# y finished chunk by chunk, spills and reads interleaved, softmax and aggregation chain reordered

**Profile.** The page is one execution under the profiler, slowest core; times in us unless marked ns, Lnnn a source line. Parts: engine busy times, 40 slices in busy tenths (PEclk is TensorE's granted clock), DMA queues, the critical chain, the costliest instruction groups (busy, mean ns, idle before and its releaser), DMA issues.

```text
span 137.8 us, 1666 instructions
## 1 busy us (share of the span) xinstructions
PE 127.9 (93%) x624; PEld 105.6 (77%) x624; DVE 89.8 (65%) x144; ACT 52.0 (38%) x88; POOL 0.5 (0%) x6
## 2 busy tenths in 40 slices
PE   7999959999999956969999999989999999999992
PEld 7877839888898834748788888768887888898891
DVE  3546996996888379999931799999960203901231
ACT  4279208889654095244083960033000101500000
POOL 1000000000000000000000000000000000000000
DMA  3999999970399900633998000000061000000233
GB/s 134 324 338 359 399 432 390 424 305 2 79 210 249 226 2 0 145 84 68 339 244 184 2 0 0 0 0 0 5 234 71 0 0 0 0 0 5 76 122 107
DMA packets 14424, 19.14 MB, mean 139 GB/s; under 512 B 9137, under 2 KB 9809, under 8 KB 13521
## 3 DMA queue, kind: packets, MB, share of 16 engines
q1 hardware_dynamic: 14416, 19.04, 43.9%
HBM read 14.84 MB, written 4.19 MB: 138 GB/s over the span
## 4 chain that ended last, share of the span: by engine, by line
PE 69%; DVE 16%; issue 5%; DMA 5%; ACT 2%; SPq 1%; POOL 0%; DVEq 0%; POOLq 0%
PE bank L693 10%; PE bank L695 9%; PE bank L694 9%; PE bank L713 7%; PE bank L751 6%; PE bank L689 6%; PE bank L752 5%; PE bank L757 5%; DMA mask_sb<-spilled 5%; PE bank L686 3%; PE bank L709 3%; DVE w_lo L505 2%; DVE s_lo L549 2%; DVE cond_lo_sb L482 2%; DVE w_hi L499 2%
## 5 line engine op out<-in xcount | busy, mean ns | idle before, releaser
L751 PE MATMUL bank<-z_hi_sb,down_hi 128*128 128x512 f32 x32 | 12.8, 400 | 1.2 <-issue 1.2
L693 PE MATMUL bank<-s_hi,cond_hi_sb 128*128 128x512 f32 (+1 forms) x36 | 13.3, 369 | 0.5 <-DVE s_lo L549 0.5
L693 PE MATMUL bank<-z_hi_sb,ffn_hi 128*128 128x512 f32 (+1 forms) x36 | 13.4, 372 | 0.0
L695 PE MATMUL bank<-z_lo_sb,ffn_hi 128*128 128x512 f32 (+1 forms) x36 | 13.2, 367 | 0.0
L694 PE MATMUL bank<-s_hi,cond_lo_sb 128*128 128x512 f32 (+1 forms) x36 | 13.2, 366 | 0.0
L694 PE MATMUL bank<-z_hi_sb,ffn_lo 128*128 128x512 f32 (+1 forms) x36 | 13.2, 366 | 0.0
L695 PE MATMUL bank<-s_lo,cond_hi_sb 128*128 128x512 f32 (+1 forms) x36 | 13.2, 366 | 0.0
L752 PE MATMUL bank<-z_hi_sb,down_lo 128*128 128x512 f32 x32 | 12.5, 391 | 0.0
L553 DVE TENSOR_TENSOR x<-bank,x 128x512 f32<-128x512 f32 x7 | 4.6, 687 | 10.2 <-PE bank L695 10.2
L358 ACT CAST z_hi_sb<-mask_sb 128x512 fp32r<-128x512 f32 x8 | 5.0, 620 | 16.4 <-DVE mask_sb L510 16.4
L709 PEld LDWEIGHTS bank<-mix,x_sb 128*128 128x128 f32 x64 | 8.4, 192 | 0.4
(11 more groups left out here) (129 smaller groups left out, 256.7 us busy)
## 6 DMA issues: line engine op xcount, KB each, us to landing
x_sb<-in_x SPq DMA_DIRECT2D x8, 256.0 KB, 7.3
x<-in_x_t SPq DMA_DIRECT2D x2, 1024.0 KB, 10.5
spilled<-x SPq DMA_DIRECT2D x8, 256.0 KB, 3.0
x_sb<-spilled SPq DMA_DIRECT2D x8, 256.0 KB, 6.0
out<-x SPq DMA_DIRECT2D x7, 256.0 KB, 2.1
w_raw<-in_attn_w SPq DMA_DIRECT2D x4, 256.0 KB, 4.6
w_raw<-in_attn_w2t SPq DMA_DIRECT2D x4, 256.0 KB, 4.9
mask_sb<-in_mask SPq DMA_DIRECT2D x2, 512.0 KB, 7.2
```

What stands on the lines that cost most here:

```text
L693: pe.matmul(dst, lhs_hi, rhs_hi, start=first, stop=False)
L695: return pe.matmul(dst, lhs_hi, rhs_lo, start=False, stop=last)
L751: pe.matmul(h_ps[j][:, :], down_hi[:, q, cols], z_hi_sb[:, q, :], start=q == 0, stop=False)
```

**Timings so far.**

| | us |
|---|---|
| time, median of 3 runs | 138.36 (138.25 to 138.81) |
| profiled execution, own time | 139.56 |
| profiled execution, span | 137.8 |
| TensorE busy in the span | 127.9 (93%) |
| VectorE busy | 89.8 (65%) |
| ScalarE busy | 52.0 (38%) |
| DMA queue q1, share of 16 engines | 43.9% |

**Computes.**

```python
x = x + gelu(cond(x) @ ((w1 @ w2) * sparse_mask) + b2)     # _L0_attn_ref over _L0_cond_ref
x = x + ffn(conv(x))                                       # _L0_ffn_ref over _L0_cond2_ref

# cond:  att = softmax(mlp(embedding));  agg_w = einsum("bk,koi->boi", att, weight)
#        out = einsum("boi,bih->boh", agg_w, x) + (att @ bias_k)[:, :, None]
# conv:  9 taps along the length, 4 groups, plus c @ c_weight and a bias per channel
# ffn:   base = x @ W_org;  coeffs = softmax(x.mean(axis=1) @ Wq @ keys)
#        out = base + sum over 8 experts of coeffs * (x @ lora_down) @ lora_up
```

**Patch.**

- SyncE: wq is loaded ahead of ffn_w and x1(1); for group 0 the spills and the reads back are interleaved, and each chunk's edge read is issued ahead of its main read.
- TensorE: y(0) keeps its first 16 products over all chunks and then finishes chunk by chunk; the product with wq comes after the third chunk. The ctx products and the att_rows product are issued earlier. coef_on_rows goes from behind base(g, 0) into its middle. The waits for conv(0)'s weights move ahead of y_chunk(2), and conv(0) stays between the third and the fourth chunk of y(1).
- VectorE: the ctx add goes into the softmax chain, the aggregation chain ahead of the att_rows copy, lo_of_s ahead of lo_of_cond; two of four lora_down subtractions and sum_z(0) change places with residuals.
- ScalarE: the casts for the context weights, lora_down and ffn_w are spread among the Gelus.

```diff
...
 
-            def spills(g):
-                for n, c in enumerate(CHUNKS):
-                    sp.wait_ge(x1_ok, g * Q + n + 1)
-                    sp.dma_start(spilled[g, c].rearrange("i p n -> p i n"),
-                                 x1[:, g, c, :].rearrange("p (i n) -> p i n", i=PG)).then_inc(spill_ok[g][c], 16)
-
-            def regroup(g):
-                for c in CHUNKS:
-                    sp.wait_ge(spill_ok[g][c], 16)
-                    sp.dma_start(flat(main32)[c * ER:(c + 1) * ER, :],
-                                 spilled[g, c].rearrange("i (r m) n -> (i r) (m n)", r=RL)).then_inc(main_in, 16)
-                    if c == 0:
-                        sp.dma_start(flat(edge32)[ER:2 * ER, 0:(M - 1) * GB],
-                                     spilled[g, c].rearrange("i (r m) n -> (i r) (m n)", r=RL)[:, GB:M * GB]).then_inc(edge_in, 16)
-                    if c == Q - 1:
-                        sp.dma_start(flat(edge32)[0:ER, GB:M * GB],
-                                     spilled[g, c].rearrange("i (r m) n -> (i r) (m n)", r=RL)[:, 0:(M - 1) * GB]).then_inc(edge_in, 16)
+            def spill(g, n):
+                c = CHUNKS[n]
+                sp.wait_ge(x1_ok, g * Q + n + 1)
+                sp.dma_start(spilled[g, c].rearrange("i p n -> p i n"),
+                             x1[:, g, c, :].rearrange("p (i n) -> p i n", i=PG)).then_inc(spill_ok[g][c], 16)
+
+            def regroup(g, n):
+                c = CHUNKS[n]
+                there = spilled[g, c].rearrange("i (r m) n -> (i r) (m n)", r=RL)
+                sp.wait_ge(spill_ok[g][c], 16)
+                if c == 0:
+                    sp.dma_start(flat(edge32)[ER:2 * ER, 0:(M - 1) * GB], there[:, GB:M * GB]).then_inc(edge_in, 16)
+                if c == Q - 1:
+                    sp.dma_start(flat(edge32)[0:ER, GB:M * GB], there[:, 0:(M - 1) * GB]).then_inc(edge_in, 16)
+                sp.dma_start(flat(main32)[c * ER:(c + 1) * ER, :], there).then_inc(main_in, 16)
 
...
             load_x(1)
+            sp.wait_ge(s_masked, Q)
+            sp.dma_start(wq_sb, wq).then_inc(wq_in, 16)
             sp.wait_ge(w2_hi_ok, Q - 1)
...
             load_x1(1)
-            sp.wait_ge(s_masked, Q)
-            sp.dma_start(wq_sb, wq).then_inc(wq_in, 16)
-
-            spills(0)
+
+            spill(0, 0)
+            spill(0, 1)
             sp.wait_ge(cond_mm, Q)
             sp.wait_ge(edge_zero, 2)
-            regroup(0)
-            spills(1)
+            regroup(0, 0)
+            spill(0, 2)
+            spill(0, 3)
+            for n in range(1, Q):
+                regroup(0, n)
+
+            for n in range(Q):
+                spill(1, n)
             sp.wait_ge(down_hi_ok, Q)
...
             sp.wait_ge(edge_zero, 4)
-            regroup(1)
+            for n in range(Q):
+                regroup(1, n)
             store(0)
...
                 nc.scalar.copy(conv_hi[:, v, :], conv_raw[:, v, :]).then_inc(conv_hi_ok, 1)
+
+            def context_weights(rows, src):
+                for g in range(NG):
+                    nc.scalar.copy(edge_w2[rows, g], src[rows, g, :].bitcast(F32).rearrange("p (g o) -> p g o", g=GROUPS).unsqueeze(2)
+                                   .broadcast_to([ER, GROUPS, RP, PG])).then_inc(ctx_w_ok, 1)
+
+            act.wait_ge(ctx_step, 3)
+            context_weights(slice(2 * ER, 3 * ER), ctx_hi)
+            gelu(0, 0)
+            context_weights(slice(3 * ER, P), ctx_lo)
+            gelu(0, 1)
             act.wait_ge(const_in, 16)
...
                            cpart("onehot", P, 2 * ER).unsqueeze(1).broadcast_to([P - 2 * ER, M * GROUPS, BG])).then_inc(onehot_ok, 1)
-            act.wait_ge(ctx_step, 3)
-            for rows, src in ((slice(2 * ER, 3 * ER), ctx_hi), (slice(3 * ER, P), ctx_lo)):
-                for g in range(NG):
-                    nc.scalar.copy(edge_w2[rows, g], src[rows, g, :].bitcast(F32).rearrange("p (g o) -> p g o", g=GROUPS).unsqueeze(2)
-                                   .broadcast_to([ER, GROUPS, RP, PG])).then_inc(ctx_w_ok, 1)
-            act.wait_ge(down_in, 16)
-            hi_of_weight(down_raw, down_hi, down_hi_ok, range(Q))
-            gelu(0, 0)
+            gelu(0, 2)
             act.wait_ge(keys_mm, 1)
             nc.scalar.copy(folded_keys[:, :, :], keys_ps.rearrange("p (q e) -> p q e", q=Q)).then_inc(keys_ok, 1)
-            for n in range(1, Q):
-                gelu(0, n)
+            gelu(0, 3)
+            act.wait_ge(down_in, 16)
+            hi_of_weight(down_raw, down_hi, down_hi_ok, (0, 1))
             act.wait_ge(ffn_in, 16)
...
                 hi_of_cond(1, q)
-            hi_of_weight(ffn_raw, ffn_hi, ffn_hi_ok, (0, 1))
             hi_of_edge(0)
             hi_of_main(0)
+            hi_of_weight(down_raw, down_hi, down_hi_ok, (2, 3))
             gelu(1, 0)
             gelu(1, 1)
+            hi_of_weight(ffn_raw, ffn_hi, ffn_hi_ok, (0, 1))
             gelu(1, 2)
...
                 hi_of_z(0, grp)
+            hi_of_weight(ffn_raw, ffn_hi, ffn_hi_ok, (2, 3))
             gelu(1, 3)
-            hi_of_weight(ffn_raw, ffn_hi, ffn_hi_ok, (2, 3))
             act.wait_ge(up_in, 16)
...
             nc.vector.tensor_scalar(logits[:, :], logits[:, :], att_max[:, 0:1], None, ALU.subtract).then_inc(soft, 1)
+            dve.wait_ge(ctx_mm, 1)
+            nc.vector.tensor_tensor(ctx32[:, :, :], ctx_ps.rearrange("p (g o) -> p g o", g=NG),
+                                    part("ctx_bias").unsqueeze(1).broadcast_to([P, NG, C]), ALU.add).then_inc(ctx_step, 1)
             dve.wait_ge(att_exp_ok, 1)
...
             lo_of_w(2)
-            dve.wait_ge(att_mm, 1)
-            nc.vector.tensor_copy(att_rows[:, :, :], att_rows_ps.rearrange("p (t k) -> p t k", t=NT)).then_inc(att_rows_ok, 1)
-            lo_of_w(3)
             dve.wait_ge(bias_k_in, 16)
...
             nc.vector.tensor_tensor(agg_parts[B:2 * B, :], agg[:, :], agg_parts[0:B, :].bitcast(F32), ALU.subtract).then_inc(agg_step, 1)
+            dve.wait_ge(att_mm, 1)
+            nc.vector.tensor_copy(att_rows[:, :, :], att_rows_ps.rearrange("p (t k) -> p t k", t=NT)).then_inc(att_rows_ok, 1)
+            lo_of_w(3)
             dve.wait_ge(agg_step, 4)
...
             mix_group(0)
-            dve.wait_ge(ctx_mm, 1)
-            nc.vector.tensor_tensor(ctx32[:, :, :], ctx_ps.rearrange("p (g o) -> p g o", g=NG),
-                                    part("ctx_bias").unsqueeze(1).broadcast_to([P, NG, C]), ALU.add).then_inc(ctx_step, 1)
             dve.wait_ge(mix_ok, 1)
...
             for q in range(Q):
+                lo_of_s(q)
+            for q in range(Q):
                 lo_of_cond(0, q)
-            for q in range(Q):
-                lo_of_s(q)
             dve.wait_ge(ctx_step, 1)
...
             mix_group(1)
+            residual(0, 0)
             bias_group(1)
+            residual(0, 1)
             dve.wait_ge(conv_hi_ok, 2)
-            residual(0, 0)
             nc.vector.tensor_tensor(conv_lo[:, :], conv_raw[:, 0, :], conv_hi[:, 0, :].bitcast(F32), ALU.subtract).then_inc(conv_lo_ok, 1)
-            residual(0, 1)
+            residual(0, 2)
+            dve.wait_ge(keys_mm, 1)
+            zero_edges()
+            residual(0, 3)
             for g in range(NG):
...
                                         conv_hi[0:2 * ER, 1, :].bitcast(F32), ALU.subtract).then_inc(conv_lo_ok, 1)
-                residual(0, g + 2)
-            dve.wait_ge(keys_mm, 1)
-            zero_edges()
             for q in range(Q):
                 lo_of_cond(1, q)
-            lo_of_weight(down_raw, down_hi, down_lo, down_hi_ok, down_ok, range(Q))
+            lo_of_weight(down_raw, down_hi, down_lo, down_hi_ok, down_ok, (0, 1))
             second_edge(0)
...
             lo_of_main(0)
-            for n in range(Q - 1):
-                residual(1, n)
+            residual(1, 0)
+            residual(1, 1)
+            lo_of_weight(down_raw, down_hi, down_lo, down_hi_ok, down_ok, (2, 3))
+            residual(1, 2)
             transpose_z(0, 0)
...
             lo_of_z(0, 3)
+            sum_z(0)
             residual(1, 3)
-            sum_z(0)
             dve.wait_ge(z_hi, GROUPS)
...
                 for q in range(Q):
+                    if c == 0 and q == 2:
+                        coef_on_rows(g)
                     mm = three(out_ps[c][:, :], ffn_hi[:, q, cols], ffn_lo[:, q, cols], z_hi_sb[:, q, :], z_lo_sb[:, q, :], q == 0, False)
...
                     pe.matmul(logits_ps, h2[:, :], part("w2"), start=True, stop=True).then_inc(mlp_mm, 1)
-            pe.wait_ge(w1_lo_ok, 2)
-            for q in range(Q):
-                s_kind(w1_lo, w2_hi, 1, q)
-            pe.wait_ge(w2_lo_ok, 2)
-            for q in range(Q):
-                s_kind(w1_hi, w2_lo, 1, q)
             pe.wait_ge(emb_ok, 2)
...
             mm.then_inc(ctx_mm, 1)
+            pe.wait_ge(w1_lo_ok, 2)
+            for q in range(Q):
+                s_kind(w1_lo, w2_hi, 1, q)
```

(35 more changed lines are left out.)

**Outcome.** Slower: a run takes 2.4% more time than it did.

The changed kernel takes 141.64 us (median of 4, 141.15 to 142.63), beside 138.31 us of the kernel before in the same runs; the ratio is 1.0243, with a 95% interval of 1.0174 to 1.0312. The profiled execution took 142.63 us, its span is 140.8 us. A ratio compares only executions within 1.5% of the fastest of their kernel, so it can differ a little from the quotient of the medians printed beside it.

The account below looks back on a forecast made before the run. TensorE was taken to bound the kernel, busy 127.9 of 137.8 us, so only waits could be won; 1.4 us from the coefficients' placement and 0.5 us before delta(0) gave about 1.9 us, so 136.5 us, range 135.2 to 137.7.

Parts of the forecast that it names:

- The wait before cond(0): TensorE's 1.6 us wait shrinks by about 1 us, as the ctx add leaves the way and aggregation fills a VectorE hole.
- the edges land near 43.5: Group 0's edges read back, before conv(0), land near 43.5 instead of 47.93 us, coming from the first two chunks.
- the wait of 3.1 us before conv(0): TensorE's 3.1 us wait for the edges read back should go, as they land earlier.
- the head start: After conv(0), where TensorE takes up z: about 3.5 us earlier, most of it given back later.
- a little longer: TensorE's wait for z after conv(0), lengthened by two more VectorE subtractions before the transposes; no separate size given.
- the router's coefficients are ready near 73.7: Coefficients ready as before, as the late last-chunk residual and spill hold up lora_up, its cast and the router's Exp.
- placed in the middle: Coefficients taken inside base(0, 0) rather than after it: gains 1.4 us, about half of VectorE's 2.94 us wait.
- some 3 us: TensorE, now early, must wait this long for the router's coefficients inside base(0, 0).
- the 0.5 us wait before delta(0): TensorE's 0.5 us wait before delta(0) also goes, as VectorE scales h earlier.
- The prediction's own way to a slower time: Edges only 2 us earlier, coefficients near 76.2, remaining base work later, about 139.4 us; slower by over 0.5% had chance 0.08.

**Why the prediction was wrong.**

The prediction was 136.5 us, 1.9 us faster than before; measured were 141.64 us, slower. **The main cause is that the router's coefficients of group 0 came 3.3 us late, at 77.0 instead of 73.7 us, at a place where TensorE now asks for them 1.4 us of products earlier than before.** With the residual alone put back ahead of the reduction, which brings them to 72.8 us, the ratio to the kernel before fell from 1.0243 to 0.9981; with the Exp alone moved ahead of the cast of lora_up, which brings them to 69.1 us, to 0.9985. In a kernel with unused products put into TensorE's two waits they came 2.0 us later still, at 79.0, as the load before them took longer, and it took 143.6 us, 2.0 us more.

- **The wait before cond(0) shrinks by about 1 us, the edges land near 43.5, the wait of 3.1 us before conv(0) goes.** Right, the edges within 0.9 us. TensorE starts cond(0) 1.4 us earlier (19.31 for 20.68), the edges land at 44.35, conv(0) starts 3.6 us earlier (49.46 for 53.03).
- **"I put the head start there at about 3.5 us"**, there being where TensorE takes up z, the result of the convolution of group 0. Mis-sized: it was 1.7 us (the last z cast ends at 60.26 for 61.97). Of the 3.6 us by which conv(0) starts earlier, VectorE lost 0.56 us waiting for a Gelu that ScalarE now starts behind two lora_down casts, and 1.29 us on two lora_down subtractions now placed between the main parts and the transposes. Both were in the diff; only the second was in the sum, as "a little longer".
- **"So the router's coefficients are ready near 73.7, as before."** This is the step that failed. The delay of the residual behind the 3.7 us reduction should have been made up by the head start; with 1.7 us of that, lora_up was issued 1.85 us later than before. And the load itself took 6.94 instead of 5.5 us, a term that the prediction did not have: in the order before, the reduction ended 3.1 us after the load was issued, and with the zeroing of the edges behind it kept the reads back for group 1 until 3.7 us behind the load; now it ends ahead of the load, and these 1.5 MB are issued 0.7 us behind it. With the reads alone held until lora_up had landed, the load took 5.6 us, and the ratio was 1.0022. Together that is 1.85 + 1.45 = 3.3 us in this pair of traces; the load's own time was not steady in the changed order, 5.6 to 9.0 us.
- **"placed in the middle, about half of that, 1.4 us, is the gain"**, that being the 2.94 us for which VectorE waited until TensorE, behind all of base(0, 0), took the coefficients. The sign was wrong with late coefficients: the product of group 0 with them was at 77.05 instead of 76.30 us, and six products more (1.4 us) were left behind it. TensorE waited 2.1 us for them; the "some 3 us" of the prediction would have been 2.3 by its own numbers (the middle of base(0, 0) at 74.9 less 3.5, the coefficients at 73.7). With that placement alone undone, the ratio was 1.0062.
- **The clock was not in the sum.** From about 78.0 us, some 0.9 us after TensorE took up work behind the wait for the coefficients (2.1 us), its granted clock was 0.50 for about 3.4 us: eight products took 3.4 us, for which 1.8 are enough at full clock. No edit took this term away by itself, but two traces without it give its size. From the product with the coefficients to delta(0), the first of group 0's products with lora_up, the changed kernel took 16.3 us; with the reads held, and in the kernel before with only the residual and this product moved, the same work took 14.7 us at full clock. So it is about 1.6 us. Behind the wait for z (3.1 us) the clock also fell, but what that cost, some 1.5 us, was hidden, as TensorE still had to wait for the coefficients. A kernel with unused products in both waits kept the clock full behind the first and took 143.6 us. The Trainium skill's page "TensorE: Matmul & The Clock Gate", section "HAM oscillation — how this bites in real kernels", describes a kernel in which each wait for a transfer is long enough for the next tile of its loop to start at half rate. The trace agrees in that a fall followed both of these waits, though 0.5 to 0.9 us into the work. It did not follow others: behind a wait of 3.1 us in the profiled execution of the kernel before, and of 3.5 us in one run, the clock stayed full.

The sum by the two traces: the product with the coefficients 0.75 us later, 1.4 us of products more behind it, 1.6 us of half clock, and the 0.5 us wait before delta(0) gone; 3.2 us by that, while delta(0) starts at 93.4 instead of 90.3 us, 3.1 us later. From there on the kernels go alike (span 140.8 for 137.8).

That even without the late coefficients the kernel is only as fast as before, and not 1.9 us faster, can be read from the trace of the kernel with the Exp alone moved: the head start at z is 1.8 us, the half clock behind the 3.2 us wait for z takes some 1.5 us of it back, the 0.5 us wait before delta(0) is gone, and delta(0) starts at 89.34 us, 0.9 us earlier than before. One execution with the residual back had the full clock throughout and took 136.71 us, where the median of its ten was 138.63. That is one execution, and no run isolates this second loss. Nor does a fall always cost time: 19 of 25 later executions of the kernel before had a mean clock of 0.987 or 0.988, as one such fall gives, and they took no longer (median 138.2 us) than the other six, at 0.997 or more (138.9). Where it fell in them no trace shows.

The prediction's own way to a slower time had the right path, late coefficients inside base(0, 0), at 76.2 us and 139.4 us, but not the right trigger: it was to come from edges that land only 2 us earlier, and they landed 3.6 us earlier. Half of the head start was lost behind conv(0) instead. It also lacked the slower load and the half clock.

**What to carry to other kernels.**

Before an operation is moved behind a long one, list what is issued on its completion on every queue, and follow that to the place where the bounding engine asks for it; here a residual of 0.7 us released a spill, the load behind it in one issue list, the cast behind that and the Exp behind that. A bounding engine, the one whose work sets the time, should ask for a late result as late as it can: moving the demand forward is a gain only while the result is early, and turns into a wait, and perhaps a half clock behind it, as soon as it is not (undoing that move alone took the ratio from 1.0243 to 1.0062). An order that frees one transfer sooner can put it beside another that matters more; here the reads of group 1 beside the load of lora_up.

**What the runs showed of the hardware.**

- A load of 1 MB was 5.4 to 5.6 us in flight alone or with 3.7 us of lead, and 5.6 to 9.0 us with some 1.5 MB of reads issued 0.7 us behind it on the same queue. So here an earlier issue did not protect a transfer from later ones. The Trainium skill's page "DMA: Bandwidth & Descriptors", section "Queues, rings and completion order", says that on each DMA engine descriptors are consumed in ring order, but data descriptors carry no barrier, so that a later one may finish its write before an earlier one. No run here shows whether that is what slowed the load: in the changed kernel the first read landed at 73.9 us, behind the load at 72.6. Why the spread is this wide is open.
- TensorE's half clock did not follow the length of the wait alone. The clock stayed full behind waits of 3.1 us (kernel before, profiled execution) and 3.5 us, and fell to 0.50 behind waits of 3.1 and 2.1 us in the changed kernel. In one and the same execution, with two parts of the change, it fell behind a wait of 2.6 us and stayed full behind one of 3.5 us.
